# Graph network on one core: the attribute products of two blocks on the two halves of TensorE's rows

## The chip, the core and the metric

The program runs on one core of one Trainium2 chip. The metric is the device time of one execution in microseconds (us). TensorE appears in the profile as PE (matmuls) and PEld (weight loads), VectorE as DVE, ScalarE as ACT, GpSimd as POOL, SyncE as SP.

## The reference

Four stages follow each other: a message-passing layer with a GRU, an expert layer, an attention layer over the same graph, and a shared MLP with small experts. The change lies in the first one alone:

```
edge_in = jnp.concatenate([h[row], h[col], edge_attr], axis=-1)
msg = jax.nn.relu(edge_in @ W1.T + b1) @ W2.T + b2
agg = jax.ops.segment_sum(msg, row, num_segments=h.shape[0])
gx = agg @ W_ih.T + b_ih
```

There are 3125 nodes of 256 features and 53125 edges with 64 attributes each. `edge_in @ W1.T` is a sum of three parts: that of the source node, that of the destination node, and that of the edge's 64 attributes. All is in float32.

## The kernel before, in words

Edges are sorted by the tile of 125 nodes (`T`) that holds their source, and cut into blocks of 128 edges (`B`). `message_phase` runs over `EB` = 440 such blocks. Before it, `node_phase` has computed the two node parts: `m.a` in SBUF holds the one as three bfloat16 pieces, `b_table` in DRAM the other. What happens for one block `q`:

- SP loads the records of two blocks at once (lines 445 and 446): `attr` is [128 edges, 2, 64 attributes], `tail` the node numbers.
- POOL gathers the 128 destination rows of `b_table` into `got` (line 456).
- DVE builds a one-hot matrix `oh` of each edge's node in the tile (line 474), ACT narrows it to bfloat16 `thin` (line 500).
- PE transposes the attributes of two blocks in one go, so that `attrT` is [128 rows, 128 edges], with the first block's attributes on rows 0 to 63 and the second's on rows 64 to 127 (line 526, even blocks only), and `thin` for every block (line 528). ACT copies both out of PSUM (lines 507 and 508).
- PE forms the block's sum in one PSUM bank, `p_pre` (`sum_up`): the attribute product in float32 (line 534), then three bfloat16 products that pick the source node's pieces (line 536). The weight of line 534 is `w[:, b % 2, :]`, [128 rows, 256 columns]; `message_ready` has put the 64 rows of the weight at the half of the block in question and zeros at the other, so that a product over all 128 rows of `attrT` takes one block alone.
- DVE adds `got` and writes `msg` (line 482), ACT applies relu (line 513), PE sums the messages by node with `oh` (line 544, `segment`), and DVE adds that to `acc` (line 490).

Each engine runs its own list. `pipelined` lays the stages out with lags counted in blocks: on PE, step `s` issues `segment` of block s-7, `sum_up` of block s-4 and `turn` (the transposes) of block s-2, in this order. `U` = 20 blocks are written out in one round of the loop; two rounds ahead of it and what is left behind it are written out with fixed numbers. `U` also is the number of buffers of `got` and `oh`, and twice that of `attr`. When the loop goes round, each engine that needs them loads the tile numbers of the coming blocks into registers (`values_load_multi_w_load_instructions`, line 58). `after(eng, sem, n)` is a wait for `n` increments, left out where n is not positive.

PSUM has eight banks, all in use: two each of `p_t`, `p_oh`, `p_pre` and `p_seg`. `sum_up` waits for `copied` of its own block and for `added` of block q-2, which frees the bank of `p_pre`.

The GRU phase behind it (`gru_phase`) starts after a barrier of all engines. Its lines 612 and 613 and the hidden-gates phase's lines 1740 and 1741 come up in the prediction: in both, products over 128 rows are followed by one over few rows (12 in bfloat16 at line 613, 2 in float32 at line 1741).

Of the kernel before, what the change touches and what calls it, by code (L numbers as in the profile page):

```python
# [9 lines left out]
ALU = mybir.AluOpType  # L10
# [4 lines left out]
N, D = 3125, 256  # L15
E = 53125
EA = 64
T = 125
NT = N // T
B = 128  # L20
# [4 lines left out]
REC = EA + 2  # L25

EB = (E + (B - 1) * NT) // B
U = 20
EB += -EB % 8

PB = (E + (2 * B - 1) * NT) // (2 * B)
# [8 lines left out]

def pipelined(eng, n, stages, U=2, row=None):

# [3 lines left out]
    most = max(st[0] for st in stages)  # L46
    first, end = (most + 2 * U - 1) // U, n // U
    if end - first < 2:
# [3 lines left out]
    back += -back % 4  # L52
    ahead = U - min((lag for lag, _ in looking), default=0)

# [32 lines left out]
def after(eng, sem, count):  # L87

    if not isinstance(count, int) or count > 0:
        eng.wait_ge(sem, count)  # L90


class Pool_:


    last = None
# [314 lines left out]
def message_phase(nc, m, recs, b_table, shared=None):  # L411

    with phase(nc, shared) as a:
        w = m.w1c
        attr = [a.sb(f"m_attr{b}", [B, 2, EA]) for b in range(U // 2)]
        tail = [a.sb(f"m_tail{b}", [B, 2, 2]) for b in range(U // 2)]
        got = [a.sb(f"m_got{b}", [B, D]) for b in range(U)]
        oh = [a.sb(f"m_oh{b}", [B, T]) for b in range(U)]
        thin = [a.sb(f"m_thin{b}", [B, T], BF16) for b in range(4)]
        attrT = [a.sb(f"m_attrT{b}", [2 * EA, B]) for b in range(2)]  # L420
        ohT = [a.sb(f"m_ohT{b}", [T, B], BF16) for b in range(4)]
        msg = [a.sb(f"m_msg{b}", [B, D + 1]) for b in range(4)]
        p_t = [a.ps(f"m_pt{b}", [B, 512]) for b in range(2)]
        p_oh = [a.ps(f"m_poh{b}", [T, 1024], BF16) for b in range(2)]
        p_pre = [a.ps(f"m_pre{b}", [B, 512]) for b in range(2)]
        p_seg = [a.ps(f"m_seg{b}", [T, 512]) for b in range(2)]
        rec_in = [a.sem(f"m_rec_in{b}") for b in range(U // 2)]
        got_in = m.indirect_sems(U)
        thinned, zeroed = a.sem("m_thinned"), a.sem("m_zeroed")
        marked, turned, copied, pre, added, relued, summed, taken, cleared = (  # L430
            a.sem("m_" + s) for s in ("marked", "turned", "copied", "pre", "added", "relued", "summed", "taken", "cleared"))
        block = a.block()

        @block.sync
        def _(sp):
            def load(k, b):
                q = U * k + 2 * b
                for h in range(2):
                    after(sp, got_in[2 * b + h], 16 * k)
                    sp.sem_inc(m.tick, 1)  # L440
                after(sp, turned, q + 1 - U + 1)
                sp.sem_inc(m.tick, 1)
                two = recs[bass.ds(q * B, 2 * B), :].rearrange("(h p) c -> p h c", h=2)
                with nc.allow_non_contiguous_dma(reason="two words of each record"):
                    sp.dma_start(tail[b][:, :, :], two[:, :, EA:REC]).then_inc(rec_in[b], 16)
                sp.dma_start(attr[b][:, :, :], two[:, :, 0:EA]).then_inc(rec_in[b], 16)
            pipelined(sp, EB // 2, [(0, load)], U // 2)

        @block.gpsimd
        def _(pool):  # L450
            def gather(k, b):
                q = U * k + b
                pool.wait_ge(rec_in[b // 2], 32 * (k + 1))
                after(pool, added, q - U + 1)
                pool.sem_inc(m.tick, 1)
                nc.gpsimd.indirect_dma_start(  # L456
                    out=got[b][:, :], out_offset=None, in_=b_table,
                    in_offset=bass.IndirectOffsetOnAxis(ap=tail[b // 2][:, b % 2, 1:2].bitcast(U32), axis=0)
                ).then_inc(got_in[b], 16)
            pipelined(pool, EB, [(0, gather)], U)  # L460

        @block.vector
        def _(dve):
            for b in range(4):
                nc.vector.memset(msg[b][:, D:D + 1], 1.0).then_inc(cleared, 1)

            def mark(k, b):
                q = U * k + b
                dve.wait_ge(rec_in[b // 2], 32 * (k + 1))
                after(dve, summed, q - U + 1)  # L470
                if isinstance(k, int) and q < 5:
                    nc.vector.memset(m.acc[:, 5 * q:5 * q + 5, 0:D + 1], 0.0).then_inc(zeroed, 1)
                    nc.vector.memset(m.acc[:, 5 * q:5 * q + 5, D + 1:D + 2], 1.0)
                nc.vector.tensor_scalar(oh[b][:, :], m.ramp[:, 0:T], tail[b // 2][:, b % 2, 0:1], None,
                                        ALU.is_equal).then_inc(marked, 1)

            def add(k, b):
                q = U * k + b
                dve.wait_ge(pre, q + 1)
                dve.wait_ge(got_in[b], 16 * (k + 1))  # L480
                after(dve, summed, q - 3)
                nc.vector.tensor_tensor(msg[b % 4][:, 0:D], p_pre[b % 2][:, 0:D], got[b][:, :], ALU.add).then_inc(added, 1)  # L482

            def take(k, b, t):
                q = U * k + b
                dve.wait_ge(summed, q + 1)
                dve.wait_ge(zeroed, 5)
                after(dve, taken, q)
                sums = tile_of(m.acc, t)[:, 0:D + 1]
                nc.vector.tensor_tensor(sums, sums, p_seg[b % 2][:, 0:D + 1],  # L490
                                        ALU.add).then_inc(taken, 1)
            pipelined(dve, EB, [(8, take, NT - 1), (5, add), (0, mark)], U, m.src_tile)

        @block.scalar
        def _(act):
            def narrow(k, b):
                q = U * k + b
                act.wait_ge(marked, q + 1)
                after(act, turned, q - 3)
                nc.scalar.copy(thin[b % 4][:, :], oh[b][:, :]).then_inc(thinned, 1)  # L500

            def copy(k, b):
                q = U * k + b
                act.wait_ge(turned, q + 1)
                after(act, pre, q - 2 if b % 2 == 0 else q - 3)
                if b % 2 == 0:
                    nc.scalar.copy(attrT[b // 2 % 2][:, :], p_t[b // 2 % 2][:, 0:B])
                nc.scalar.copy(ohT[b % 4][:, :], p_oh[b % 2][:, 0:B]).then_inc(copied, 1)  # L508

            def relu(k, b):  # L510
                q = U * k + b
                act.wait_ge(added, q + 1)
                nc.scalar.activation(msg[b % 4][:, 0:D], msg[b % 4][:, 0:D], ACT.Relu).then_inc(relued, 1)  # L513
            pipelined(act, EB, [(6, relu), (3, copy), (1, narrow)], U)

        @block.tensor
        def _(pe):
            pe.wait_ge(cleared, 4)

            def turn(k, b):  # L520
                q = U * k + b
                pe.wait_ge(thinned, q + 1)
                after(pe, copied, q - 1)
                if b % 2 == 0:
                    pe.wait_ge(rec_in[b // 2], 32 * (k + 1))
                    nc.tensor.transpose(p_t[b // 2 % 2][:, 0:B], attr[b // 2][:, :, :].rearrange("p h a -> p (h a)"),
                                        m.ident[:, :])
                nc.tensor.transpose(p_oh[b % 2][:, 0:B], thin[b % 4][:, :], m.ident_b[:, :]).then_inc(turned, 1)

            def sum_up(k, b, t):  # L530
                q = U * k + b
                pe.wait_ge(copied, q + 1)
                after(pe, added, q - 1)
                nc.tensor.matmul(p_pre[b % 2][:, 0:D], attrT[b // 2 % 2][:, :], w[:, b % 2, :], start=True, stop=False)  # L534
                for i in range(3):
                    last = nc.tensor.matmul(p_pre[b % 2][:, 0:D], ohT[b % 4][:, :],  # L536
                                            tile_of(m.a, t)[:, i * D:(i + 1) * D], start=False, stop=(i == 2))
                last.then_inc(pre, 1)

            def segment(k, b):  # L540
                q = U * k + b
                pe.wait_ge(relued, q + 1)
                after(pe, taken, q - 1)
                nc.tensor.matmul(p_seg[b % 2][:, 0:D + 1], oh[b][:, :], msg[b % 4][:, :], start=True, stop=True).then_inc(summed, 1)  # L544
            pipelined(pe, EB, [(7, segment), (4, sum_up, NT - 1), (2, turn)], U, m.src_tile)
# [1754 lines left out]
```

## Time and profile before

| | us |
|---|---|
| median of 3 runs (2802.02 to 2808.74) | 2803.0 |
| the profiled execution | 2804.74 |
| its span | 2802.9 |
| PE busy over the span | 2132.6 (76%) |
| POOL busy over the span | 1845.6 (66%) |
| DVE busy over the span | 1671.4 (60%) |
| ACT busy over the span | 1050.9 (37%) |
| line 534 (attribute products), first to last start | 608.0 to 1221.8 |

The profiled execution took 1.7 us more than the median, and its span is 1.8 us shorter than its own time. Shares of the whole span say little here, since the stages have different limits: the message phase is to be read by itself. A busy PE means that matmuls were under way, not that they ran at their peak. "issue" as a releaser means that the profile shows nothing that the engine waited for. A matmul's start in a timeline is where it took its turn behind the one before; its length includes the way through the array, so the distance between two starts is what one costs in a row of them.

### The profile page before, as it was taken

How to read it: one execution, taken by the hardware profiler on the slowest of the kernel's cores; microseconds unless marked ns; L12 is line 12 of the kernel's file. 1: busy time of each engine (PE TensorE's matmuls, PEld its weight loads, DVE VectorE, ACT ScalarE, POOL GpSimd, SP SyncE). 2: the span in 40 equal slices, each digit the busy share in tenths (PEclk: the TensorE clock that was granted, in tenths of full speed). 3: DMA queues.
4: the chain of work that ended last, by engine and by line, in shares of the span. 5: the costliest groups of instructions: out<-in, count | busy, mean ns of one | idle time of the engine just before them, and what ended most of it. 6: DMA issues, size and time to landing. Idle time of an engine off the chain costs nothing. (4 is left out here: it accounts for less than half of the span.)

```text
span 2802.9 us, 52549 instructions
## 1 busy us (share of the span) xinstructions
PE 2132.6 (76%) x10419; PEld 1588.5 (57%) x10420; DVE 1671.4 (60%) x5478; ACT 1050.9 (37%) x3540; POOL 1845.6 (66%) x1991
## 2 busy tenths in 40 slices
PE   1007699739999999979677999996577666676787
PEld 0003233228888888854576999994355555555455
DVE  8827881037777777758601222225588888887556
ACT  0002011126666666633202333335444444444432
POOL 3767777767766666647566777776577777776420
PEclk9559555569999999989657999997788999988899
DMA  7343444435544444553631111114444444447000
GB/s 263 69 102 90 81 92 88 95 71 131 129 118 119 117 118 118 115 154 101 252 92 45 37 36 38 36 34 117 99 104 106 105 105 105 105 104 121 1 15 32
DMA packets 396567, 270.62 MB, mean 97 GB/s; under 512 B 306059, under 2 KB 344537, under 8 KB 395458
## 3 DMA queue, kind: packets, MB, share of 16 engines
q0 software_dynamic: 74816, 146.67, 20.4%
q1 hardware_dynamic: 308508, 98.71, 14.8%
q10 hardware_dynamic: 13158, 24.28, 2.7%
q8 instruction: 32, 0.52, 0.1%
q14 instruction: 53, 0.43, 0.1%
HBM read 198.32 MB, written 70.55 MB: 96 GB/s over the span
## 5 line engine op out<-in xcount | busy, mean ns | idle before, releaser
L925 POOL DMA_INDIRECT sb_a_got<-scratch_table,sb_a_rec x464 | 448.7, 967 | 159.1 <-issue 111.5
L456 POOL DMA_INDIRECT sb_m_got<-scratch_b_table,sb_m_tail x440 | 416.3, 946 | 195.0 <-issue 113.6
L1478 POOL DMA_INDIRECT scratch_recs<-sb_rec,sb_ss_pos x384 | 370.7, 965 | 132.9 <-issue 123.7
L1044 PE MATMUL ps_a_po<-sb_a_got,sb_a_probT 128*125 128x258 f32 x928 | 297.3, 449 | 169.4 <-issue 129.2
L275 POOL DMA_INDIRECT scratch_recs<-sb_sd_rec,sb_sd_pos x304 | 303.1, 997 | 106.2 <-issue 90.7
L1044 PEld LDWEIGHTS ps_a_po<-sb_a_got,sb_a_probT 128*125 128x125 f32 x928 | 182.4, 219 | 221.2 <-issue 173.1
L544 PE MATMUL ps_m_seg<-sb_m_msg,sb_m_oh 128*125 128x257 f32 x880 | 285.8, 407 | 11.5 <-issue 11.2
L534 PE MATMUL ps_m_pre<-sb_w1c,sb_m_attrT 128*128 128x256 f32 x880 | 263.3, 381 | 0.4 <-ACT sb_m_ohT L508 0.4
L482 DVE TENSOR_TENSOR sb_m_msg<-ps_m_pre,sb_m_got 128x256 f32<-128x256 f32 x440 | 186.3, 423 | 96.5 <-PE ps_m_pre L536 91.0
L490 DVE TENSOR_TENSOR sb_acc<-sb_acc,ps_m_seg 125x257 f32 x440 | 186.0, 423 | 59.8 <-issue 34.9
L856 ACT ACTIVATE sb_e_hid<-ps_e_ph,sb_b1s 128x128 f32<-128x128 f32 x448 | 121.7, 382 | 266.3 <-PE ps_e_ph L827 266.2
L1009 ACT ACTIVATE sb_a_score<-sb_a_score,sb_a_top 125x256 f32<-125x256 f32 x232 | 117.8, 508 | 268.2 <-DVE sb_peak L978 195.7
L827 PEld LDWEIGHTS ps_e_ph<-sb_e_tokT,sb_e_wg 128*128 128x128 f32 x1792 | 213.7, 196 | 8.2 <-ACT sb_e_tokT L849 5.4
L827 PE MATMUL ps_e_ph<-sb_e_tokT,sb_e_wg 128*128 128x128 f32 x1792 | 214.2, 279 | 4.8 <-ACT sb_e_tokT L849 3.7
L536 PE MATMUL ps_m_pre<-sb_a,sb_m_ohT 125*128 x1320 | 217.5, 273 | 0.0
L878 DVE TENSOR_TENSOR sb_e_ans<-ps_e_py,sb_e_b 128x256 f32<-128x256 f32 x56 | 23.8, 424 | 312.1 <-PE ps_e_py L837 312.1
L837 PE MATMUL ps_e_py<-sb_w2s,sb_e_hid 128*128 x896 | 202.5, 379 | 0.0
L513 ACT ACTIVATE sb_m_msg<-sb_m_msg 128x256 f32<-128x256 f32 x440 | 185.3, 421 | 25.5 <-DVE sb_m_msg L482 24.3
L534 PEld LDWEIGHTS ps_m_pre<-sb_w1c,sb_m_attrT 128*128 128x128 f32 x880 | 167.7, 191 | 25.1 <-ACT sb_m_ohT L508 0.6
L837 PEld LDWEIGHTS ps_e_py<-sb_w2s,sb_e_hid 128*128 128x128 f32 x896 | 166.0, 190 | 20.3
L947 DVE TENSOR_SCALAR sb_a_mark<-sb_a_mark,sb_a_got 128x125 f32<-128x125 f32 x464 | 126.8, 331 | 82.5 <-DMA sb_a_got<-scratch_table,sb_a_rec 80.8
L536 PEld LDWEIGHTS ps_m_pre<-sb_a,sb_m_ohT 125*128 125x128 bf16 x1320 | 129.1, 98 | 70.1 <-issue 0.5
(367 smaller groups left out, 4405.8 us busy)
## 6 DMA issues: line engine op xcount, KB each, us to landing
scratch_recs<-sb_fs_blank SPq DMA_DIRECT2D x22, 660.0 KB, 9.9
sb_m_attr<-scratch_recs SPq DMA_DIRECT2D x220, 64.0 KB
sb_rec<-in_edge_attr SPq DMA_DIRECT2D x26, 512.0 KB
scratch_gates<-sb_hg_row ACTq DMA_DIRECT2D x25, 375.0 KB
sb_g_gate<-scratch_gates SPq DMA_DIRECT2D x25, 375.0 KB
sb_w1s<-in_L_ffn_W SPq DMA_DIRECT2D x8, 1024.0 KB, 13.1
sb_w2s<-in_L_ffn_W SPq DMA_DIRECT2D x8, 1024.0 KB, 11.3
sb_a_got<-scratch_table,sb_a_rec POOLq DMA_INDIRECT x464
```

Of the source, the lines that this page charges most:

```text
L275: nc.gpsimd.indirect_dma_start(out=recs, out_offset=bass.IndirectOffsetOnAxis(ap=pos[b][:, g:g + 1].bitcast(U32), axis=0), in_=rec[b][:, g ...
L456: nc.gpsimd.indirect_dma_start(out=got[b][:, :], out_offset=None, in_=b_table, in_offset=bass.IndirectOffsetOnAxis(ap=tail[b // 2][:, b % ...
L482: nc.vector.tensor_tensor(msg[b % 4][:, 0:D], p_pre[b % 2][:, 0:D], got[b][:, :], ALU.add).then_inc(added, 1)
L490: nc.vector.tensor_tensor(sums, sums, p_seg[b % 2][:, 0:D + 1], ALU.add).then_inc(taken, 1)
L534: nc.tensor.matmul(p_pre[b % 2][:, 0:D], attrT[b // 2 % 2][:, :], w[:, b % 2, :], start=True, stop=False)
L536: last = nc.tensor.matmul(p_pre[b % 2][:, 0:D], ohT[b % 4][:, :], tile_of(m.a, t)[:, i * D:(i + 1) * D], start=False, stop=(i == 2))
L544: nc.tensor.matmul(p_seg[b % 2][:, 0:D + 1], oh[b][:, :], msg[b % 4][:, :], start=True, stop=True).then_inc(summed, 1)
L827: last = nc.tensor.matmul(p_h[b][j // 4][:, (j % 4) * B:(j % 4 + 1) * B], wg[b][:, i, j * B:(j + 1) * B], tokT[b][:, i, :], start=(i == 0) ...
L837: last = nc.tensor.matmul(p_y[b][:, 0:D], hid[b][:, j, :], tile_of(w2s, e * 8 + j), start=(j == 0), stop=(j == 7))
L925: nc.gpsimd.indirect_dma_start(out=got[b][:, h, :], out_offset=None, in_=table, in_offset=bass.IndirectOffsetOnAxis(ap=rec[b][:, h, 1:2].b ...
L1044: last = nc.tensor.matmul(p_o[b % 2][:, 0:HC], probT[b % 4][:, h * T:(h + 1) * T], got[b][:, h, :], start=(h == 0), stop=(h == 1))
L1478: nc.gpsimd.indirect_dma_start(out=recs, out_offset=bass.IndirectOffsetOnAxis(ap=at.bitcast(U32), axis=0), in_=rec[b][:, g, :], in_offset= ...
```

## The change

The attribute product of a block no longer runs over 128 rows of which 64 hold zeros. At every even block, PE issues two products (line 537 of the changed kernel) over 64 rows each: `attrT[0:64]` with the weight's rows 0 to 63 into the bank of block b, and `attrT[64:128]` with rows 64 to 127 into the bank of block b+1. Odd blocks issue only their three bfloat16 products, which add to that bank. `p_pre` therefore has three banks in place of two, `p_t` one in place of two, and `U` goes from 20 to 24, a multiple of 2, 3 and 4. The wait for `added` is left at even blocks alone. The loop's range follows from U: it goes round 16 times in place of 20, and 48 blocks in place of 40 are written out ahead of it.

```
--- before.py
+++ after.py
@@ -25,7 +25,7 @@
 REC = EA + 2
 
 EB = (E + (B - 1) * NT) // B
-U = 20
+U = 24
 EB += -EB % 8
 
 PB = (E + (2 * B - 1) * NT) // (2 * B)
@@ -420,9 +420,9 @@
         attrT = [a.sb(f"m_attrT{b}", [2 * EA, B]) for b in range(2)]
         ohT = [a.sb(f"m_ohT{b}", [T, B], BF16) for b in range(4)]
         msg = [a.sb(f"m_msg{b}", [B, D + 1]) for b in range(4)]
-        p_t = [a.ps(f"m_pt{b}", [B, 512]) for b in range(2)]
+        p_t = a.ps("m_pt", [B, 512])
         p_oh = [a.ps(f"m_poh{b}", [T, 1024], BF16) for b in range(2)]
-        p_pre = [a.ps(f"m_pre{b}", [B, 512]) for b in range(2)]
+        p_pre = [a.ps(f"m_pre{b}", [B, 512]) for b in range(3)]
         p_seg = [a.ps(f"m_seg{b}", [T, 512]) for b in range(2)]
         rec_in = [a.sem(f"m_rec_in{b}") for b in range(U // 2)]
         got_in = m.indirect_sems(U)
@@ -479,7 +479,7 @@
                 dve.wait_ge(pre, q + 1)
                 dve.wait_ge(got_in[b], 16 * (k + 1))
                 after(dve, summed, q - 3)
-                nc.vector.tensor_tensor(msg[b % 4][:, 0:D], p_pre[b % 2][:, 0:D], got[b][:, :], ALU.add).then_inc(added, 1)
+                nc.vector.tensor_tensor(msg[b % 4][:, 0:D], p_pre[b % 3][:, 0:D], got[b][:, :], ALU.add).then_inc(added, 1)
 
             def take(k, b, t):
                 q = U * k + b
@@ -504,7 +504,7 @@
                 act.wait_ge(turned, q + 1)
                 after(act, pre, q - 2 if b % 2 == 0 else q - 3)
                 if b % 2 == 0:
-                    nc.scalar.copy(attrT[b // 2 % 2][:, :], p_t[b // 2 % 2][:, 0:B])
+                    nc.scalar.copy(attrT[b // 2 % 2][:, :], p_t[:, 0:B])
                 nc.scalar.copy(ohT[b % 4][:, :], p_oh[b % 2][:, 0:B]).then_inc(copied, 1)
 
             def relu(k, b):
@@ -523,17 +523,21 @@
                 after(pe, copied, q - 1)
                 if b % 2 == 0:
                     pe.wait_ge(rec_in[b // 2], 32 * (k + 1))
-                    nc.tensor.transpose(p_t[b // 2 % 2][:, 0:B], attr[b // 2][:, :, :].rearrange("p h a -> p (h a)"),
+                    nc.tensor.transpose(p_t[:, 0:B], attr[b // 2][:, :, :].rearrange("p h a -> p (h a)"),
                                         m.ident[:, :])
                 nc.tensor.transpose(p_oh[b % 2][:, 0:B], thin[b % 4][:, :], m.ident_b[:, :]).then_inc(turned, 1)
 
             def sum_up(k, b, t):
                 q = U * k + b
                 pe.wait_ge(copied, q + 1)
-                after(pe, added, q - 1)
-                nc.tensor.matmul(p_pre[b % 2][:, 0:D], attrT[b // 2 % 2][:, :], w[:, b % 2, :], start=True, stop=False)
+                if b % 2 == 0:
+                    after(pe, added, q - 1)
+                    for h in range(2):
+                        half = slice(h * EA, (h + 1) * EA)
+                        nc.tensor.matmul(p_pre[(b + h) % 3][:, 0:D], attrT[b // 2 % 2][half, :], w[half, h, :],
+                                         start=True, stop=False)
                 for i in range(3):
-                    last = nc.tensor.matmul(p_pre[b % 2][:, 0:D], ohT[b % 4][:, :],
+                    last = nc.tensor.matmul(p_pre[b % 3][:, 0:D], ohT[b % 4][:, :],
                                             tile_of(m.a, t)[:, i * D:(i + 1) * D], start=False, stop=(i == 2))
                 last.then_inc(pre, 1)
```

How the instructions move, on PE. Before, the end of a `segment`, an even block's `sum_up`, the transposes, and the start of the odd block's step, in the body of the loop (`ps_m_seg` is `segment`, `ps_m_pre` `sum_up`, `ps_m_pt` and `ps_m_poh` the transposes; an ISA row sets the address of a piece of `m.a`):

```order
L544 MATMUL ps_m_seg1<-sb_m_msg1,sb_m_oh5 125x257 [waits m_taken,m_relued]
L534 MATMUL ps_m_pre0<-sb_w1c,sb_m_attrT0 128x256 [waits m_added,m_copied]
L536 ISA
L536 MATMUL ps_m_pre0<-sb_a,sb_m_ohT0 128x256
L536 ISA
L536 MATMUL ps_m_pre0<-sb_a,sb_m_ohT0 128x256
L536 ISA
L536 MATMUL ps_m_pre0<-sb_a,sb_m_ohT0 128x256
L526 MATMUL ps_m_pt1<-sb_ident,sb_m_attr5 128x128 [waits m_rec_in5,m_copied,m_thinned]
L528 MATMUL ps_m_poh0<-sb_ident_b,sb_m_thin2 125x128
L544 MATMUL ps_m_seg0<-sb_m_msg2,sb_m_oh6 125x257 [waits m_taken,m_relued]
L534 MATMUL ps_m_pre1<-sb_w1c,sb_m_attrT0 128x256 [waits m_added,m_copied]
```

Now, the same place, up to the transposes:

```order
L548 MATMUL ps_m_seg1<-sb_m_msg1,sb_m_oh5 125x257 [waits m_taken,m_relued]
L537 MATMUL ps_m_pre2<-sb_w1c,sb_m_attrT0 128x256 [waits m_added,m_copied]
L537 MATMUL ps_m_pre0<-sb_w1c,sb_m_attrT0 128x256
L540 ISA
L540 MATMUL ps_m_pre2<-sb_a,sb_m_ohT0 128x256
L540 ISA
L540 MATMUL ps_m_pre2<-sb_a,sb_m_ohT0 128x256
L540 ISA
L540 MATMUL ps_m_pre2<-sb_a,sb_m_ohT0 128x256
L526 MATMUL ps_m_pt<-sb_ident,sb_m_attr5 128x128 [waits m_rec_in5,m_copied,m_thinned]
```

The odd block's product over rows 64 to 127 has moved up one step, directly behind the even block's, and into another bank. Behind the transpose of the attributes it goes on:

```order
L528 MATMUL ps_m_poh0<-sb_ident_b,sb_m_thin2 125x128
L548 MATMUL ps_m_seg0<-sb_m_msg2,sb_m_oh6 125x257 [waits m_taken,m_relued]
L540 ISA [waits m_copied]
L540 MATMUL ps_m_pre0<-sb_a,sb_m_ohT1 128x256
L540 ISA
L540 MATMUL ps_m_pre0<-sb_a,sb_m_ohT1 128x256
L540 ISA
L540 MATMUL ps_m_pre0<-sb_a,sb_m_ohT1 128x256
```

The odd block's step has kept its three bfloat16 products and has lost the attribute product and the wait for `added`; the wait for `copied` stands at the register instruction now.

## Rows read from the trace of the kernel before

**Rows 1.** 900 to 1000 us: length, busy PE, PEld, DVE, ACT, POOL; clock, DMA share, GB/s

```profile
900.00:1000.00 100.00, 97.72 (x607) 80.85 (x606) 74.79 (x214) 63.37 (x251) 68.10 (x72) 1.00 0.48 119
```

**Rows 2.** Timeline of PE, one pair of blocks (start, length in us, engine, line, tiles)

```profile
899.82 0.27 PE L526 MATMUL ps_m_pt<-sb_ident,sb_m_attr 128*128 128x128 f32 x1
899.93 0.22 PE L528 MATMUL ps_m_poh<-sb_ident_b,sb_m_thin 128*125 128x128 bf16 x1
899.99 0.65 PE L544 MATMUL ps_m_seg<-sb_m_msg,sb_m_oh 128*125 128x257 f32 x2
900.48 0.59 PE L534 MATMUL ps_m_pre<-sb_w1c,sb_m_attrT 128*128 128x256 f32 x2
900.91 0.49 PE L536 MATMUL ps_m_pre<-sb_a,sb_m_ohT 125*128 x3
901.24 0.22 PE L528 MATMUL ps_m_poh<-sb_ident_b,sb_m_thin 128*125 128x128 bf16 x1
901.30 0.65 PE L544 MATMUL ps_m_seg<-sb_m_msg,sb_m_oh 128*125 128x257 f32 x2
901.78 0.59 PE L534 MATMUL ps_m_pre<-sb_w1c,sb_m_attrT 128*128 128x256 f32 x2
902.21 0.49 PE L536 MATMUL ps_m_pre<-sb_a,sb_m_ohT 125*128 x3
902.54 0.27 PE L526 MATMUL ps_m_pt<-sb_ident,sb_m_attr 128*128 128x128 f32 x1
```

**Rows 3.** The page's costliest groups, the attribute product of line 534

```profile
L534 PE MATMUL ps_m_pre<-sb_w1c,sb_m_attrT 128*128 128x256 f32 x880 | 263.3, 381 | 0.4 <-ACT sb_m_ohT L508 0.4
```

**Rows 4.** Timeline of PE in the GRU phase, products of 12 rows between products of 128

```profile
1279.87 1.13 PE L612 MATMUL ps_g_pn<-sb_fold,sb_g_sT 128*125 128x256 f32 x4
1280.93 0.32 PE L613 MATMUL ps_g_pn<-sb_fold_parts,sb_g_cT 12*125 12x256 bf16 x1
1281.18 0.43 PE L600 MATMUL ps_g_ps<-sb_ident,sb_acc 125*128 125x125 f32 x2
...
1281.69 1.98 PE L612 MATMUL ps_g_prz<-sb_fold,sb_g_sT 128*125 128x512 f32 x4
1283.60 0.43 PE L613 MATMUL ps_g_prz<-sb_fold_parts,sb_g_cT 12*125 12x512 bf16 x1
1283.96 0.48 PE L612 MATMUL ps_g_pn<-sb_fold,sb_g_sT 128*125 128x256 f32 x1
```

**Rows 5.** Durations (min/median/max ns), lines 612 and 613; the page, line 536

```profile
L612 PE MATMUL ps_g_pn<-sb_fold,sb_g_sT x100: 379/379/482, 1241.1 to 1345.5; 128*125 128x256 f32 x100
...
L613 PE MATMUL ps_g_pn<-sb_fold_parts,sb_g_cT x25: 318/318/318, 1242.1 to 1345.8; 12*125 12x256 bf16 x25
...
L536 PE MATMUL ps_m_pre<-sb_a,sb_m_ohT 125*128 x1320 | 217.5, 273 | 0.0
```

**Rows 6.** Timeline of PE in the hidden-gates phase, two float32 passes over 2 rows

```profile
442.91 3.78 PE L1740 MATMUL ps_p_wide<-sb_fw_wih,sb_hg_hT 128*125 128x512 f32 x4 [0.46 <-ACT sb_hg_hT L1749]
446.62 2.06 PE L1741 MATMUL ps_p_wide<-sb_hg_rows,sb_ones 2*125 2x512 f32 x2
448.61 2.07 PE L1740 MATMUL ps_hg_pt<-sb_fw_wih,sb_hg_hT 128*125 128x256 f32 x4
```

**Rows 7.** Timeline of PE where the message loop goes round

```profile
907.98 0.27 PE L526 MATMUL ps_m_pt<-sb_ident,sb_m_attr 128*128 128x128 f32 x1
...
910.19 0.69 PE L544 MATMUL ps_m_seg<-sb_m_msg,sb_m_oh 128*125 128x257 f32 x2 [0.57 <-issue]
...
911.48 0.27 PE L526 MATMUL ps_m_pt<-sb_ident,sb_m_attr 128*128 128x128 f32 x1
```

**Rows 8.** Timeline of POOL, early in the message phase and after it

```profile
604.90 0.96 POOL L456 DMA_INDIRECT sb_m_got<-scratch_b_table,sb_m_tail  x1 [0.30 <-issue]
606.16 0.94 POOL L456 DMA_INDIRECT sb_m_got<-scratch_b_table,sb_m_tail  x1 [0.30 <-issue]
...
1225.16 1.81 POOL L643 MEMSET sb_t_blank<- 128x2048 f32 x1 [22.13 <-POOLq L135]
```

More of the change, by code:

```diff
@@ L27 @@
 EB = (E + (B - 1) * NT) // B
-U = 20
+U = 24
 EB += -EB % 8
@@ L422, in message_phase @@
         msg = [a.sb(f"m_msg{b}", [B, D + 1]) for b in range(4)]
-        p_t = [a.ps(f"m_pt{b}", [B, 512]) for b in range(2)]
+        p_t = a.ps("m_pt", [B, 512])
         p_oh = [a.ps(f"m_poh{b}", [T, 1024], BF16) for b in range(2)]
-        p_pre = [a.ps(f"m_pre{b}", [B, 512]) for b in range(2)]
+        p_pre = [a.ps(f"m_pre{b}", [B, 512]) for b in range(3)]
         p_seg = [a.ps(f"m_seg{b}", [T, 512]) for b in range(2)]
@@ L481, in add @@
                 after(dve, summed, q - 3)
-                nc.vector.tensor_tensor(msg[b % 4][:, 0:D], p_pre[b % 2][:, 0:D], got[b][:, :], ALU.add).then_inc(added, 1)
+                nc.vector.tensor_tensor(msg[b % 4][:, 0:D], p_pre[b % 3][:, 0:D], got[b][:, :], ALU.add).then_inc(added, 1)
             def take(k, b, t):
@@ L506, in copy @@
                 if b % 2 == 0:
-                    nc.scalar.copy(attrT[b // 2 % 2][:, :], p_t[b // 2 % 2][:, 0:B])
+                    nc.scalar.copy(attrT[b // 2 % 2][:, :], p_t[:, 0:B])
                 nc.scalar.copy(ohT[b % 4][:, :], p_oh[b % 2][:, 0:B]).then_inc(copied, 1)
@@ L525, in turn @@
                     pe.wait_ge(rec_in[b // 2], 32 * (k + 1))
-                    nc.tensor.transpose(p_t[b // 2 % 2][:, 0:B], attr[b // 2][:, :, :].rearrange("p h a -> p (h a)"),
+                    nc.tensor.transpose(p_t[:, 0:B], attr[b // 2][:, :, :].rearrange("p h a -> p (h a)"),
                                         m.ident[:, :])
@@ L532, in sum_up @@
                 pe.wait_ge(copied, q + 1)
-                after(pe, added, q - 1)
-                nc.tensor.matmul(p_pre[b % 2][:, 0:D], attrT[b // 2 % 2][:, :], w[:, b % 2, :], start=True, stop=False)
+                if b % 2 == 0:
+                    after(pe, added, q - 1)
+                    for h in range(2):
+                        half = slice(h * EA, (h + 1) * EA)
+                        nc.tensor.matmul(p_pre[(b + h) % 3][:, 0:D], attrT[b // 2 % 2][half, :], w[half, h, :],
+                                         start=True, stop=False)
                 for i in range(3):
-                    last = nc.tensor.matmul(p_pre[b % 2][:, 0:D], ohT[b % 4][:, :],
+                    last = nc.tensor.matmul(p_pre[b % 3][:, 0:D], ohT[b % 4][:, :],
                                             tile_of(m.a, t)[:, i * D:(i + 1) * D], start=False, stop=(i == 2))
```

## The prediction

> **What bounds the kernel now.** I read the busy time by stretches first. In the message phase PE is busy 97.72 of 100 us at a granted clock of 1.00 (2.4 GHz), DVE 74.79, ACT 63.37 and POOL 68.10 [rows 1]. As a busy PE need not be PE at its peak, the timeline comes next. From one transpose of the attributes (line 526) to the next, two blocks, PE takes 902.54 - 899.82 = 2.72 us without a gap [rows 2]: 0.17 for three transposes, 0.49 + 0.48 for the two `segment` products, 0.43 + 0.43 for the two attribute products, 0.33 + 0.33 for the bfloat16 ones. The other engines work 2.0 us (DVE) and 1.7 us (ACT) in such a time, by their shares. POOL's gathers, where nothing holds them, start every 1.25 us [rows 8], 2.50 us a pair, so that POOL would be the next bound, 0.22 us a pair below PE. A barrier ends the phase: POOL, done with its gathers, idles 22.13 us before the first work of the next phase [rows 8]. So what PE gains or loses here goes into the end time in full.
>
> **What an attribute product costs.** Line 534 ran x880 for 440 blocks [rows 3]: each float32 product is two passes of 256 columns, 0.215 us each (two starts 0.43 apart). Two blocks have four passes, 0.86 us. The loads of the weights lie beside the passes: no gap stands before or between them.
>
> **The edits, one by one**
>
> *Half the rows.* A pass over 64 rows is no shorter: at line 613 a product over 12 rows and 256 columns lasts 318 ns, one over 125 rows at line 536 lasts 273 [rows 5]. All gain has to come from passes that run at the same time.
>
> *Side by side.* PE gets the passes in this order: first half pass one, first half pass two, second half pass one, second half pass two. Call them a1, a2, b1, b2. In all rows read, matmuls start in program order. a2 uses the rows that a1 uses and has to follow it; b1 comes behind a2 in the program but uses other rows and another bank, so it can run beside a2; b2 has to follow b1. That is three pass times, 3 x 0.215 = 0.645 us, not two. No row shows products on different rows of the array, so this is bounded: 0.43 (two by two) from below, 0.86 (none together) from above. I take 0.645, since both bounds need more than the order of the program gives: the lower one needs b1 to start before a2, the upper one needs tiles that don't overlap at all.
>
> The Trainium skill, "TensorE: Matmul & The Clock Gate", Part 3, says that matmuls start and end strictly in program order, and that a weight load passes a matmul in flight only where its group of rows differs. By that rule a2 and b1 are the one pair that overlaps; no row here shows two row groups.
>
> *Changing the number of rows in use.* The GRU phase shows it, at the same clock. Four passes of 256 columns over 128 rows should take 4 x 0.215 = 0.86 us; from their start to that of the 12-row product it is 1.06 [rows 4], 0.20 more. With 512 columns it is 1.91 against 4 x 0.43 = 1.72, 0.19 more. The 12-row product itself takes 0.25 for 0.11 of streaming (0.33 / 3, rows 2) with 256 columns and 0.36 for 0.215 with 512, 0.14 more each time. Part of it is the weight load, which now stands before the first matmul in place of beside the one ahead: 482 ns against 379, 0.10 for float32, and 318 against 273, 0.045 for bfloat16 [rows 5]. What is left, 0.09 to 0.10, is the array running empty. Float32 over 2 rows shows the same at half the speed: four passes take 3.71 us and two 1.99, where 8 x 0.215 x 2 = 3.44 and 1.72 would do, 0.27 more each [rows 6]. In the changed kernel the 64-row group begins with a float32 load (0.20) and the next 128-row group with a bfloat16 one (0.14): 0.34 us a pair. Bounds: 0 (64 rows needs no such change) and 0.34; I take 0.34, as both small row counts in the trace pay it.
>
> The Trainium skill, "TensorEngine Tiling (Array Packing)", Key Properties, says that a change of the tiling mode drains TensorE. By that rule 64 rows pay as 12 do, and the 0.09 to 0.10 in rows 4 and 5 agree with it.
>
> *Sum a pair.* 0.645 + 0.34 - 0.86 = +0.125 us. All 220 pairs: +27.5 us.
>
> *U = 24.* Where the loop goes round, the pair takes 911.48 - 907.98 = 3.50 us, 0.78 more than 2.72, with 0.57 of PE waiting for "issue" [rows 7]. Four rounds fewer: -3.1 us. Bounds: 0 (more numbers are loaded each round) and -3.1; I take -3.1. Four more buffers of `got`, `oh` and two of `attr` buy nothing, since POOL is ahead already.
>
> *Banks and waits.* An even block waits for `added` of block q-2 as before. Between the end of block q-2's products and that wait now lie the transposes (0.17), two `segment` (0.97) and one light `sum_up` (0.33), nearly 1.5 us, for an add that needs 0.42 after a start some 0.2 behind the product. One `p_t` costs nothing: its copy is covered by the wait for `copied` that was there. The steps become uneven, about 1.95 us (even) and 0.9 (odd), but a message has two whole steps, 2.8 us, for add and relu. What would come late first is DVE in the light step, with some 1.0 us of work; the heavy one gives it back.
>
> *Total.* +27.5 - 3.1 = +24 us. The profiled execution (2804.7, span 2802.9) would go to 2829; it lies 1.7 above the median, so the forecast for the median is 2803 + 24 = **2827 us**.
>
> **The rivals**
>
> *Not slower: two by two with the price of the change (chance 0.13).* If the hardware starts b1 beside a1, four passes take 0.43 us, and the pair 0.43 + 0.34 - 0.86 = -0.09: -20 - 3 = -23 us, 2780. The place is the group of line 537. The order in the program speaks against it. It decides from the point where the group streams in under 0.52 us (0.86 - 0.34).
>
> The Trainium skill, "TensorEngine Tiling (Array Packing)", Theoretical Speedup, gives up to 2x where the contraction is 64 or less. By that figure this rival's 0.43 us is what to expect, and the sum would be 2780; no row here shows it.
>
> *Not slower: three passes and no price for the change (0.10).* If going to 64 rows doesn't empty the array, a pair gains 0.215: -47 - 3 = -50 us, 2753. Lines 613 and 1741 speak against it, but at 12 and 2 rows.
>
> *About the same (0.10).* Three passes and a price of half, 0.17: 0.645 + 0.17 - 0.86 = -0.045, some -10 - 3; or three passes and 0.24, +5 - 3. Between 2790 and 2808.
>
> *Slower still: b1's weights come late (0.16).* If the load for b1 has to wait until a2 has started, b1 starts 0.10 (a float32 load) after a2, and the pair costs 0.225 more than before: +50 - 3, 2850.
>
> *The change doesn't do what it says (0.12).* Nothing overlaps: 0.86 + 0.34 - 0.86 = +0.34 a pair, +75 - 3 = +72, 2875.
>
> **How the numbers follow.** My forecast, three passes and 0.34, has a chance of 0.39. The range runs from the two-by-two case (2780) to past the late load (2850), widened by a few us for the roundings of 220 small terms: 2776 to 2858. It leaves out the 2753 and 2875 cases, 0.10 + 0.12, and a little of the edges counts against the 0.78 inside. Within 0.3% (8.4 us, about what a measurement can tell from no change) lies most of the fourth case: 0.10. Slower are the forecast, the late load and no overlap: 0.39 + 0.16 + 0.12 = 0.67. Faster are the two first rivals, 0.23.
>
> **What the changed profile would show.** Right: from one transpose of the attributes to the next 2.84 us, at a clock of 1.00; the first matmul of line 537 starts together with its own weight load, 0.09 to 0.10 after `segment` has streamed, and lasts 0.10 longer than the others; the four matmuls of line 537 start at 0, 0.32 (with the load), 0.32 and 0.53; the first of line 540 at even blocks again starts with its load; message phase 24 us longer, all behind it as before. Wrong: matmuls of line 537 starting two by two (2780), a distance of 2.5 us or less a pair with loads beside the matmul ahead (no price for the change), four in a row 0.215 apart (2875), or an idle PE waiting for `added` or `copied`, which would be a cost that I set at nothing.

## The result, and the profile after

The changed kernel is faster: 2783.3 us (median of 16 runs) against 2809.8 (16 runs of the kernel before), ratio 0.9911, 95% interval 0.9897 to 0.9925, some 25 us less. Its profiled execution has a span of 2776.1 us, 26.8 less than before.

The whole gain lies in the message phase. The transposes of the attributes, one per pair of blocks, ran from 606.9 to 1218.4 us before, as line 526 by itself shows (count, durations, first and last start):

```profile
L526 PE MATMUL ps_m_pt<-sb_ident,sb_m_attr x220: 273/274/447, 606.9 to 1218.4; 128*128 128x128 f32 x110
```

and run from 603.5 to 1187.7 now:

```profile
L526 PE MATMUL ps_m_pt<-sb_ident,sb_m_attr x220: 273/275/448, 603.5 to 1187.7; 128*128 128x128 f32 x110
```

That is 611.5 against 584.2 us, 27.3 less. In the same stretch as [rows 1], PE is as busy as before at the same clock, and POOL, DVE and ACT still have room (length, busy PE, PEld, DVE, ACT, POOL, clock, DMA share, GB/s):

```profile
900.00:1000.00 100.00, 97.65 (x639) 64.87 (x637) 71.71 (x226) 65.85 (x264) 73.16 (x78) 1.00 0.52 127
```

The timeline of PE over one pair, to be set against [rows 2] (start, length in us, engine, line, tiles):

```profile
899.76 0.28 PE L526 MATMUL ps_m_pt<-sb_ident,sb_m_attr 128*128 128x128 f32 x1
899.87 0.22 PE L528 MATMUL ps_m_poh<-sb_ident_b,sb_m_thin 128*125 128x128 bf16 x1
899.93 0.65 PE L548 MATMUL ps_m_seg<-sb_m_msg,sb_m_oh 128*125 128x257 f32 x2
900.41 0.49 PE L540 MATMUL ps_m_pre<-sb_a,sb_m_ohT 125*128 x3
900.74 0.22 PE L528 MATMUL ps_m_poh<-sb_ident_b,sb_m_thin 128*125 128x128 bf16 x1
900.80 0.65 PE L548 MATMUL ps_m_seg<-sb_m_msg,sb_m_oh 128*125 128x257 f32 x2
901.38 0.70 PE L537 MATMUL ps_m_pre<-sb_w1c,sb_m_attrT 64*128 64x256 f32 x4
902.01 0.50 PE L540 MATMUL ps_m_pre<-sb_a,sb_m_ohT 125*128 x3
902.35 0.28 PE L526 MATMUL ps_m_pt<-sb_ident,sb_m_attr 128*128 128x128 f32 x1
```

From transpose to transpose it is 902.35 - 899.76 = 2.59 us, 0.13 less than 2.72. The light step is what it was without its attribute product (0.48 from `segment` at 899.93 to line 540, 0.33 for the three products). The heavy step holds the change: `segment` starts at 900.80 and line 537 at 901.38, 0.58 later in place of 0.48, and the four passes of line 537 take 0.63 us up to line 540. If they ran one by one, four starts 0.215 apart would need 0.86 and the load. A window that ends 0.02 us after the first start shows how many had started:

```profile
901.38 0.49 PE L537 MATMUL ps_m_pre<-sb_w1c,sb_m_attrT 64*128 64x256 f32 x2
```

Two of the four are under way at once. The page's groups say the same: busy time counts a moment once, and for the same 880 passes it is 155.7 us, 0.18 each, where [rows 3] had 263.3, although one lasts longer (431 ns against 381, since the first pass of each product now includes its load):

```profile
L537 PE MATMUL ps_m_pre<-sb_w1c,sb_m_attrT 64*128 64x256 f32 x880 | 155.7, 431 | 0.4 <-ACT sb_m_ohT L508 0.4
```

Where the loop goes round, PE idles for 0.78 us, not for 0.57 as in [rows 7]. The trace names a message as what it waits for, though ACT had finished its last message before that at 918.85 + 0.42 = 919.27 and the product started at 919.90; what held PE there is worked out below, under "The heavy step last":

```profile
918.90 0.22 PE L528 MATMUL ps_m_poh<-sb_ident_b,sb_m_thin 128*125 128x128 bf16 x1
919.90 0.69 PE L548 MATMUL ps_m_seg<-sb_m_msg,sb_m_oh 128*125 128x257 f32 x2 [0.78 <-ACT sb_m_msg L513]
```

### The profile page after: what moved, and what is told of

It is laid out like the page before. It is cut to its first block and busy times, and to the rows that moved or that the text cites. A ratio compares the mean times of both kernels' runs of the same rounds, so it can differ in the third digit from the quotient of the medians.

```text
span 2776.1 us, 52126 instructions
## 1 busy us (share of the span) xinstructions
PE 2103.8 (76%) x10419; PEld 1469.2 (53%) x10420; DVE 1635.7 (59%) x5478; ACT 1046.0 (38%) x3540; POOL 1845.2 (66%) x1991
## 5 line engine op out<-in xcount | busy, mean ns | idle before, releaser
L540 PEld LDWEIGHTS ps_m_pre<-sb_a,sb_m_ohT 125*128 125x128 bf16 x1320 | 111.1, 98 | 111.8 <-issue 73.4
L500 ACT CAST sb_m_thin<-sb_m_oh 128x125 bf16<-128x125 f32 x440 | 134.8, 306 | 57.9 <-DVE sb_m_oh L474 57.8
L537 PE MATMUL ps_m_pre<-sb_w1c,sb_m_attrT 64*128 64x256 f32 x880 | 155.7, 431 | 0.4 <-ACT sb_m_ohT L508 0.4
```

What stands on the lines that cost most here:

```text
L540: last = nc.tensor.matmul(p_pre[b % 3][:, 0:D], ohT[b % 4][:, :], tile_of(m.a, t)[:, i * D:(i + 1) * D], start=False, stop=(i == 2))
```

## The experiments

All are kernels of their own, compared with the kernel before on the same chip. "A" is the product on rows 0 to 63, "B" the one on rows 64 to 127.

### Both products over all rows

```
-  ... attrT[b // 2 % 2][half, :], w[half, h, :],
+  ... attrT[b // 2 % 2][:, :], w[:, h, :],
```

> The changed kernel with both products issued at the even block as now, but over all 128 rows with the zero-padded weights, so neither overlap nor a change of rows. Theory (the gain is overlap less the price of changing rows): from one transpose of the attributes to the next 2.72 us as before, the total within 3 us of the kernel before. Rival (the moved order, three banks or U = 24 gain by themselves): 2.65 us or less a pair, 15 us or more below the kernel before.

Measured: ratio 0.9993 (0.9975 to 1.0011). From transpose to transpose (line 526) it is 2.72 us:

```profile
900.06 0.27 PE L526 MATMUL ps_m_pt<-sb_ident,sb_m_attr 128*128 128x128 f32 x1
...
902.78 0.27 PE L526 MATMUL ps_m_pt<-sb_ident,sb_m_attr 128*128 128x128 f32 x1
```

So the moved product, the third bank and U = 24 together neither gain nor cost anything that can be measured. The theory holds.

### Both products on the same half

```
-  ... attrT[b // 2 % 2][half, :], w[half, h, :],
+  ... attrT[b // 2 % 2][0:EA, :], w[0:EA, 0, :],
```

> The changed kernel with both 64-row products on rows 0 to 63 (the odd block gets the attributes and weights of the even one, its own are left out), so the price of changing rows without any overlap. Theory (two pass times are saved by overlap, and changing rows costs 0.29 a pair as read in the changed trace): 2.594 + 2 x 0.215 = 3.02 us a pair, 94 us more than the changed kernel, some 67 more than before. Rival (the gain comes from a lower price and overlap is one pass time): 2.81 a pair, 47 us more than the changed kernel.

Measured: 2867.5 us, ratio 1.0212 (1.0185 to 1.024), 64 us more than before. From transpose to transpose it is 903.16 - 900.14 = 3.02 us, as the theory had it, and not the rival's 2.81. The four passes (line 536 in this kernel) take 902.82 - 901.76 = 1.06 us where the changed kernel takes 0.63:

```profile
900.14 0.28 PE L526 MATMUL ps_m_pt<-sb_ident,sb_m_attr 128*128 128x128 f32 x1
...
901.76 1.13 PE L536 MATMUL ps_m_pre<-sb_w1c,sb_m_attrT 64*128 64x256 f32 x4
902.82 0.50 PE L539 MATMUL ps_m_pre<-sb_a,sb_m_ohT 125*128 x3
903.16 0.27 PE L526 MATMUL ps_m_pt<-sb_ident,sb_m_attr 128*128 128x128 f32 x1
```

The difference is 0.43, two full pass times. That is the overlap; and 3.02 - 2.72 = 0.30 us is the price of going to 64 rows and back, since in what is issued, and in which order, nothing but the rows differs from the kernel over all rows.

### A A B B against A B A B

```
-  for h in range(2):
+  for h, i in [(h, i) for h in range(2) for i in range(2)]:
   ...
-                   start=True, stop=False)
+                   start=(i == 0), stop=False)
```

The second kernel runs the loop over i outside, the one over h inside.

> Each 64-row float32 product issued twice (attributes counted twice), in the order A A B B (A: rows 0 to 63, B: rows 64 to 127). Theory 1 (a float32 product is one instruction to PE, its two passes are made when it runs, and products start in program order): the second A waits for the first, B starts beside the second A, six pass times, 2.594 + 4 x 0.215 = 3.455 us a pair. Theory 2 (a product on free rows may pass one that waits for its rows): four pass times, 3.02 us a pair, as in the order A B A B.

> The same four products in the order A B A B. Both theories: A and B run side by side twice, four pass times, 2.594 + 2 x 0.215 = 3.02 us a pair. What tells them apart is the distance to the order A A B B: 0.43 us a pair by theory 1, 0 by theory 2.

Measured: 2868.0 and 2866.6 us, one profiled run each, 3.03 and 3.02 us a pair. First A A B B: how many had started 0.07 us after the first, and the whole group with the product behind it:

```profile
904.08 0.49 PE L537 MATMUL ps_m_pre<-sb_w1c,sb_m_attrT 64*128 64x256 f32 x2
```

```profile
904.08 1.14 PE L537 MATMUL ps_m_pre<-sb_w1c,sb_m_attrT 64*128 64x256 f32 x8
905.15 0.50 PE L540 MATMUL ps_m_pre<-sb_a,sb_m_ohT 125*128 x3
```

Then A B A B:

```profile
902.55 1.13 PE L537 MATMUL ps_m_pre<-sb_w1c,sb_m_attrT 64*128 64x256 f32 x8
903.61 0.50 PE L540 MATMUL ps_m_pre<-sb_a,sb_m_ohT 125*128 x3
```

Eight passes take 1.07 and 1.06 us, the time that four took with both products on the same half (1.06). Passes on the same half followed each other there, so four of the eight need all of this time, and every moment of the group has an A and a B in it. The records don't name the rows; that the two that start together are an A and a B follows from this. With A A B B that is possible only if the first B starts beside the first A, ahead of the second A that stands before it in the program. Theory 1 fell, theory 2 holds.

### The same in bfloat16

```
-  attrT = [... [2 * EA, B]) ...]        -  w[half, h, :]
+  attrT = [... [2 * EA, B], BF16) ...]  +  wb[half, h, :]
```

`wb` is `w` copied to bfloat16 once; order A A B B, then A B A B.

> The attributes and their weight in bfloat16, each 64-row product issued twice in the order A A B B (attributes rounded and counted twice): one pass of 0.107 us per product, so no product has a second pass of its own. Theory 2 (a product on free rows passes one that waits for its rows, whatever its type): the four start two by two and the group streams in 2 x 0.107 = 0.21 us, the next 128-row product starts some 0.30 us after the first of the group, plus its load. Rival (what lets B pass is the float32 product's two passes; single passes keep to program order): three pass times, 0.11 us more. POOL's 2.50 us a pair becomes the bound in both.

> The same four bfloat16 products in the order A B A B: two pass times by both theories; its distance to the order A A B B is 0 by theory 2 and 0.11 us a group by the rival.

A A B B, within 0.05 us of the first start, and the group:

```profile
902.30 0.29 PE L539 MATMUL ps_m_pre<-sb_m_wb,sb_m_attrT 64*128 64x256 bf16 x2
```

```profile
902.30 0.40 PE L539 MATMUL ps_m_pre<-sb_m_wb,sb_m_attrT 64*128 64x256 bf16 x4
902.63 0.50 PE L542 MATMUL ps_m_pre<-sb_a,sb_m_ohT 125*128 x3
```

From the first of the group to line 542 it is 0.33 us, where the rival's third pass time would add 0.11; with A B A B it is 0.32:

```profile
904.08 0.39 PE L539 MATMUL ps_m_pre<-sb_m_wb,sb_m_attrT 64*128 64x256 bf16 x4
904.40 0.50 PE L542 MATMUL ps_m_pre<-sb_a,sb_m_ohT 125*128 x3
```

The products pass each other there too, so it isn't a matter of float32's two passes. (2759.0 and 2749.4 us in all, one run each: the phase of A A B B lasts 549 us, POOL's pace of 440 x 1.25 = 550.)

### How far a product can pass

Three kernels issue each product more often, always all A ahead of all B, as above with `range(4)` or `range(3)` for i.

> Each 64-row float32 product four times, A A A A B B B B (attributes counted four times). Theory 2 (products on free rows pass those that wait, however many there are in between): eight pass times, 2.594 + 6 x 0.215 = 3.89 us a pair, both rows' first products start within 0.03 us. Rival (only one or two waiting products can be passed): B starts one or more products of A later, 0.43 us each on top.

> Each 64-row float32 product three times, A A A B B B. With four each, B started beside the third A: a product passes one that waits on other rows, not two. By that rule B starts here beside the second A, one product (0.43 us) after the first, and the group takes four products' time: start of the first to start of the next 128-row product 0.635 + 3 x 0.43 = 1.93 us, 3.89 us a pair. Rival (the limit is another one, that only four products reach): B starts beside the first A, three products' time, 1.50 us and 3.46 a pair.

> Each 64-row bfloat16 product four times, A A A A B B B B, one pass each. If the limit counts products: B starts beside the third A, six passes of 0.107: start of the first to start of the next 128-row product 0.328 + 4 x 0.107 = 0.76 us. If it counts passes or loads (a float32 product has two): B can pass two or three and starts beside the second or first A, 0.65 or 0.54 us.

Four float32 products each: 3259.2 us, 4.86 us a pair. In windows that end 0.95 and 1.00 us after the first start, four and then six passes had started:

```profile
899.85 1.13 PE L538 MATMUL ps_m_pre<-sb_w1c,sb_m_attrT 64*128 64x256 f32 x4
```

```profile
899.85 1.45 PE L538 MATMUL ps_m_pre<-sb_w1c,sb_m_attrT 64*128 64x256 f32 x6
```

Four passes one by one, 0.32 for the first with its load and 0.215 for each other: two whole products of A ran alone, and the first B started beside the third A. The rival holds, theory 2 without a limit fell. Three each: 3076.4 us, 3.99 a pair. Windows that end 0.53 and 0.56 us after the first start:

```profile
903.06 0.70 PE L537 MATMUL ps_m_pre<-sb_w1c,sb_m_attrT 64*128 64x256 f32 x2
```

```profile
903.06 1.02 PE L537 MATMUL ps_m_pre<-sb_w1c,sb_m_attrT 64*128 64x256 f32 x4
```

Two passes, then four: B started beside the second A, as expected. The whole group took 905.09 - 903.06 = 2.03 us:

```profile
903.06 2.10 PE L537 MATMUL ps_m_pre<-sb_w1c,sb_m_attrT 64*128 64x256 f32 x12
905.09 0.50 PE L540 MATMUL ps_m_pre<-sb_a,sb_m_ohT 125*128 x3
```

That is 0.1 more than expected: B's first pass has its load in front of it (0.32 to B's next start, 0.215 to A's), and A and B ran 0.11 us out of step from there. Four bfloat16 products each, 0.05 us after the first, and the group:

```profile
900.85 0.29 PE L539 MATMUL ps_m_pre<-sb_m_wb,sb_m_attrT 64*128 64x256 bf16 x2
```

```profile
900.85 0.62 PE L539 MATMUL ps_m_pre<-sb_m_wb,sb_m_attrT 64*128 64x256 bf16 x8
901.40 0.50 PE L542 MATMUL ps_m_pre<-sb_a,sb_m_ohT 125*128 x3
```

B starts at once and eight passes take 0.55 us: it passes three bfloat16 products, but never more than one float32 product. The limit doesn't count products. What fits all five patterns is three waiting passes: A A B B has three behind the running one in float32 and one in bfloat16 (B starts at once), three and four float32 products have five and seven (B starts when three are left), four in bfloat16 have three (at once). Each pass has a weight load of its own, so three waiting loads would fit as well. Four or five waiting bfloat16 passes were not tried.

### A slow load on the way back

```
-  nc.tensor.matmul(p_pre[b % 3][:, 0:D], ohT[b % 4][:, :], ...)
+  nc.tensor.matmul(p_pre[b % 3][0:T, 0:D], ohT[b % 4][:, 0:T], ...)
```

> The changed kernel with 125 in place of 128 weight columns in the three bfloat16 products (the sums of the last three edges of each block lack the source part). Theory (the way back to 128 rows cost 0.10 and not 0.14 because a bfloat16 load of 128 columns is fast, of 125 is not, as at line 613): the first of these products is exposed by 0.045 in place of 0.01 us, and the three loads of 0.10 no longer hide fully: 2.63 to 2.75 us a pair, 8 to 35 us more than the changed kernel. Rival (the way back is cheap whatever the load): 2.594 a pair, same time.

Measured: 2791.9 us (one run), 2.63 us a pair, 0.04 more than the changed kernel. Line 540 has 125 weight columns here, and its three products last 0.54 us in place of 0.50:

```profile
901.69 0.70 PE L537 MATMUL ps_m_pre<-sb_w1c,sb_m_attrT 64*128 64x256 f32 x4
902.33 0.54 PE L540 MATMUL ps_m_pre<-sb_a,sb_m_ohT 125*125 x3
...
904.32 0.70 PE L537 MATMUL ps_m_pre<-sb_w1c,sb_m_attrT 64*128 64x256 f32 x4
```

The theory holds: of the 0.14 us that I took for the way back, 0.04 was the slow load of line 613's 125 columns; 128 bfloat16 columns load nearly unseen. The Trainium skill, "TensorE: Matmul & The Clock Gate", on fast weight load (Weight-path perf modes), says that it is on where there are 128 weights and the type is not float32; this run agrees.

### Four blocks per change of rows

```
-  pe.wait_ge(copied, q + 1)
-  if b % 2 == 0:
+  pe.wait_ge(copied, q + 3 if b % 4 == 0 else q + 1)
+  if b % 4 == 0:
       after(pe, added, q - 1)
-      for h in range(2):
+      for c in range(4):
+          if c == 3:
+              after(pe, added, q)
...
-  [(7, segment), (4, sum_up, NT - 1), (2, turn)]
+  [(9, segment), (6, sum_up, NT - 1), (2, turn)]
```

`p_pre` has four banks, the two transposes of a block share a bank, U is 20, `ohT` has five buffers.

> One change of rows per four blocks: four 64-row products (A B A B) at every fourth block, four banks of p_pre, p_t and p_oh of a block in one bank, U = 20, lags two blocks longer. Theory (the price is 0.29 us per change of rows and back, and POOL is next at 2.50 a pair): PE would need 2.594 - 0.145 = 2.45 a pair, POOL allows 2.50, so the phase goes from 584 to 555 or 560 us: 25 to 29 us less than the changed kernel, 2.0% less than before. Rival (the uneven steps, three light ones in a row, leave DVE and ACT behind and PE waits for added or copied): 2.6 us or more a pair, no gain.

Measured: 2766.9 us, ratio 0.9852 (0.9829 to 0.9876): 1.5% below the kernel before, where the changed kernel was 0.9% below. Groups of four start 4.88 us apart, 2.44 a pair, as the theory had it. But where the loop goes round, PE now idles 1.48 us:

```profile
908.05 1.14 PE L540 MATMUL ps_m_pre<-sb_w1c,sb_m_attrT 64*128 64x256 f32 x8
...
912.93 1.13 PE L540 MATMUL ps_m_pre<-sb_w1c,sb_m_attrT 64*128 64x256 f32 x8
...
917.03 0.69 PE L551 MATMUL ps_m_seg<-sb_m_msg,sb_m_oh 128*125 128x257 f32 x2 [1.48 <-issue]
```

The phase went to 569 us, 15 less than the changed kernel: 220 x 0.15 = 33 gained, and 18 given back where the loop goes round, as there are four rounds more and PE idles longer in each. POOL's bound (550) wasn't reached. So the price per change is shown a second time, and the total fell short of what I expected.

### The heavy step last

The same kernel with U = 24, all lags from `sum_up` on one longer, `attrT` with four and `ohT` with six buffers:

> As the run with four blocks per change of rows, but U = 24 and everything from the products on one block later, so that the heavy step (the group of four) is the last thing PE is given before the loop goes round, in place of two light steps. Theory (the 1.48 us for which PE idles per round there is its sequencer loading numbers while PE runs dry; with some 1.5 us more of work queued it is hidden): 2.44 us a pair as before, idle time per round under 0.7 us, 16 rounds: the phase from 570 to 555 us or what POOL allows (440 x 1.25 = 550), 10 to 15 us less. Rival (the loads wait for something that the queue doesn't hide): 1.5 us idle per round, 0 to 5 us less from four rounds fewer.

Measured: 2770.2 us, ratio 0.986 (0.9831 to 0.9889), 570 us of phase, nothing gained. PE idles no less (1.68 us), and the trace now names another releaser, DVE's addition to `acc` (line 491):

```profile
915.07 0.69 PE L551 MATMUL ps_m_seg<-sb_m_msg,sb_m_oh 128*125 128x257 f32 x2 [1.68 <-DVE sb_acc L491]
```

and DVE itself has stood still for 2.23 us before it:

```profile
914.18 0.42 DVE L491 TENSOR_TENSOR sb_acc<-sb_acc,ps_m_seg 125x257 f32 x1 [2.23 <-issue]
```

The name misleads. That addition had ended at 914.18 + 0.42 = 914.60, 0.47 us before the product started. What ended last is the load of tile numbers into PE's registers (line 58), which PE's sequencer carries out itself. Here it is at the four places where the loop goes round: in the kernel before [rows 7], in the changed one, with four blocks, and here (duration in ns three times, start in us twice):

```profile
L58 PEldq TENSOR_LOAD <-sb_src_tile x1: 1367/1367/1367, 908.6 to 908.6; - x1
L58 PEldq TENSOR_LOAD <-sb_src_tile x1: 1626/1626/1626, 918.0 to 918.0; - x1
L58 PEldq TENSOR_LOAD <-sb_src_tile x1: 1850/1850/1850, 914.9 to 914.9; - x1
L58 PEldq TENSOR_LOAD <-sb_src_tile x1: 1871/1871/1871, 912.9 to 912.9; - x1
```

The loads end at 909.97, 919.63, 916.75 and 914.77, and each time `segment` starts 0.2 to 0.3 us later (910.19, 919.90, 917.03, 915.07). In between PE does what had been queued when the load began, some 1.0, 1.1, 0.6 and 0.5 us, and then runs dry for 0.57, 0.78, 1.48 and 1.68. Where more is queued nothing is lost: with four float32 products per half the load is as long as in the changed kernel (minimum, median, maximum over the phase),

```profile
L58 PEldq TENSOR_LOAD <-sb_src_tile x19: 856/1619/1634, 599.2 to 1644.6; - x19
```

and no idle time of PE stands at any of these rounds, nor at those with three products. So the theory was right on what holds PE, in the kernel before too. What fell is that the heavy step, put last, gives PE more to do meanwhile: the load began with 0.5 us of work left, not with 1.5 more than before. Why the sequencer comes to the load that late, and why the load takes 1.85 us with the longer lags and 1.62 without, is open.

## Why the prediction was wrong

- **The bound.** Right: PE paces the phase at 2.72 us a pair, and the difference went into the end time in full (27.3 us of the phase, 26.8 of the span).
- **Half the rows.** Right: a pass over 64 rows takes 0.215 us as one over 128 does (four of them 1.06 us with 0.10 of load and 0.10 of the change in it, both products on one half).
- **Side by side.** Wrong, and this is the step that turned the sign. I took 0.645 us for a1, a2, b1, b2 because in all rows read matmuls start in the order of the program. Those rows show only products that share rows of the array, so they said nothing on a product whose rows are free. Measured: two by two, 0.43 us. A A B B shows why: a product on free rows passes those that wait. The Trainium skill, "TensorE: Matmul & The Clock Gate", Part 3, whose rule of strict program order I had put beside this step, is not borne out by these runs between rows 0 to 63 and 64 to 127. Nor is its other half, that a weight load passes a matmul in flight only where its rows differ: in [rows 1] all products share rows, and PEld is busy for 80.85 of 100 us beside a PE that is busy for 97.72. The Trainium skill, "TensorEngine Tiling (Array Packing)", Theoretical Speedup, gives up to 2x where a dimension is 64 or less, and here the passes gained all of it, 0.43 us in place of 0.86.
- **Changing the rows.** Right in kind, 0.30 us measured for 0.34. 0.04 of it was a slow load that isn't there.
- **Sum a pair.** -0.43 + 0.30 = -0.13, which is what the timeline shows; I had +0.125. With 220 pairs -28 us. My first rival had this mechanism and said 2780; that it came so near has some luck in it, as its price was 0.04 us a pair too high and its 3 us for U = 24 were not there.
- **U = 24.** Mis-sized: -3.1 forecast, about 0 measured. There are four rounds fewer, but each costs more: PE's load of tile numbers takes 1.63 us where it took 1.37, and PE idles 0.78 us beside it where it idled 0.57. Over the phase the rounds cost 584.2 - 219 x 2.59 = 17 us, before 611.5 - 219 x 2.72 = 16. I had named this bound (more numbers per round) and taken the other one.
- **Banks and waits.** Right: no wait for `added` or `copied` between rounds, and the kernel over all rows took the same time as before. The 0.10 us more in front of line 537 isn't a late `copied` either: ACT's copy had ended at 901.00 + 0.27 = 901.27, when `segment` was still streaming (until 900.80 + 0.48 = 901.28), and line 537 started at 901.38.
- **Readings.** The three transposes of a pair take 0.17 + 0.06 = 0.23 us, not 0.17; with 0.17 the terms listed under the bound add up to 2.66 and not to 2.72. The two gathers in [rows 8] start 1.26 us apart, not 1.25. No later sum used either.

In numbers: the range of 2776 to 2858 holds the 2777.9 of the profiled execution and the median of 2783.3, because it was wide enough for the two-by-two case, but the likeliest case, with a chance of 0.39, and all slower ones, with 0.67, went the wrong way.

## What to carry to other kernels

Two products that each fill half of the array's rows run fully side by side, in whatever order they are issued as long as no more than about three passes wait in between; issue them alternately and the question doesn't arise. What has to be paid is the change between 64 and 128 rows, 0.30 us for there and back here, so collect as many half-row products per change as banks allow: with two per change the gain was 0.13 us of 0.43, with four it was 0.28. Rows in which every product shares rows of the array are no evidence for how products on free rows are ordered; such a step deserves both bounds and an even chance. And the releaser that a trace names can be long done: compare its end with the start of what it is said to release, and look for the sequencer's own loads where a loop goes round.

## What the runs showed of the hardware

- Matmuls on different rows of the array don't keep to program order: with A A B B the first B started within 0.07 us (float32) and 0.05 us (bfloat16) of the first A.
- The reach is limited: with five and with seven float32 passes waiting, B started when three were left (one profile each).
- A change between 64 and 128 rows and back costs 0.30 us at a granted clock of 1.00, 0.04 more if the next weights have 125 columns and not 128.
- Where the loop goes round, PE's sequencer loads tile numbers for 1.37 us (U = 20) or 1.62 (U = 24), 1.85 and 1.87 with longer lags, and PE runs dry once the work queued before is done: 0.57, 0.78, 1.48 and 1.68 us, and nothing with three or four float32 products per half.
